# Experts' down product in three fp32r passes, three experts' weights held instead of four, and square roots of attention as exp of half ln

### What does this kernel compute?

```python
# attention, 16 heads of 32
q, k, v = (v_ / (jnp.linalg.norm(v_, axis=-1, keepdims=True) + EPS) for v_ in (q, k, v))
scores = jnp.einsum('bhqd,bhkd->bhqk', q, k) * tau[0]          # causal, softmax
x = x + _layernorm(attention(_layernorm(x)))
# experts: E = 64, CAP = 128 tokens each, D = 512, H = 128, top 4 of 64
xb = jnp.zeros((E, CAP, Dx)).at[eid, pos].set(flat[tok], mode='drop')
h = jax.nn.silu(jnp.einsum('ecd,edh->ech', xb, Wg)) * jnp.einsum('ecd,edh->ech', xb, Wu)
yb = jnp.einsum('ech,ehd->ecd', h, Wd)                           # the down product
# every token also goes through 2 shared experts of width 512
hs = jax.nn.silu(flat @ Sg) * (flat @ Su);  out = out + hs @ Sd
x = x + _layernorm(ffn(_layernorm(x)))
```

### Which lines change?

The down product of an expert, one fp32 matmul, becomes the three passes of `mm3`. ScalarE copies the expert's down weights to fp32r (the high part), VectorE subtracts for the low part, and VectorE does both parts of the hidden values. One pair of buffers holds the split weights, and the slots for raw weights go from four to three. In attention each Sqrt becomes Ln and then Exp with scale 0.5, both from one function table. The table loads of the whole kernel are written by hand: one at the start of attention, and in the second part one before the wait of each root and of each Exp, with a load of the Silu table behind it.

```diff
--- before.py
+++ after.py
@@ -27,6 +27,7 @@
 
 P = 128
 LN_EPS = 1e-5
+LN_EXP_SET, SILU_SET, ROOT_SET = "natural_log_exp_and_others", "silu_and_others", "sqrt_and_others"
 L2_EPS = 1e-8
 TINY = 1e-30
 QK_SCALE = 64.0
@@ -246,7 +247,8 @@
         load = sem("load_att")
         w_load = [sem(f"w_load{n}") for n in range(3)]
         x_first, x_in = sem("x_first"), sem("x_in")
-        first_ve, first_root, dve_first = sem("first_ve"), sem("first_root"), sem("dve_first")
+        first_ve, first_root, dve_first, act_first = (
+            sem(n) for n in ("first_ve", "first_root", "dve_first", "act_first"))
         norm_out, x_copied, h2_stored = sem("norm_out"), sem("x_copied"), sem("h2_stored")
         consts = sem("consts")
         wt_psum, wt_hi, wt_free = sem("wt_psum"), sem("wt_hi"), sem("wt_free")
@@ -264,6 +266,7 @@
         v_ready, half_ready, sums_done, out_psum, out_read = (
             sem(n) for n in ("v_ready", "half_ready", "sums_done", "out_psum", "out_read"))
         norm_ready, tau_ready = sem("norm_ready"), sem("tau_ready")
+        act_qkv, act_v, act_ln = sem("act_qkv"), sem("act_v"), two("act_ln")
         dve_setup, dve_x, dve_qkv, dve_head, dve_att = (
             sem("dve_setup"), sem("dve_x"), sem("dve_qkv"), sem("dve_head"), sem("dve_att"))
         dve_held, pool_held, sp_held = sem("dve_held"), sem("pool_held"), sem("sp_held")
@@ -531,11 +534,18 @@
             batch(NB - 1, True)
 
         def scalar(act):
+            act.preload_act_table_set(LN_EXP_SET)
             act.sem_inc(exp_ready, 2)
+
+            def sqrt(out, x, by_ln, done, n):
+
+                act.activation(out, x, ACT.Ln).then_inc(by_ln, 1)
+                act.wait_ge(by_ln, n)
+                act.activation(out, out, ACT.Exp, scale=0.5).then_inc(done, 1)
 
             def ln_sqrt(n, b):
                 act.wait_ge(ln_ve[n], b + 1)
-                act.activation(root[:, n, :], ve[:, n, :], ACT.Sqrt).then_inc(ln_root[n], 1)
+                sqrt(root[:, n, :], ve[:, n, :], act_ln[n], ln_root[n], b + 1)
 
             def hi_part(b, t):
                 act.wait_ge(hT_psum, b * TB + t + 1)
@@ -585,7 +595,7 @@
                     if 0 <= t < TB:
                         act.wait_ge(ss_ready, 1 + b * TB + t + 1)
                         heads = slice(0, QK if t == TB - 1 else QK + HEADS)
-                        act.activation(nrm[:, heads], ss[:, heads], ACT.Sqrt).then_inc(nrm_ready, 1)
+                        sqrt(nrm[:, heads], ss[:, heads], act_qkv, nrm_ready, b * TB + t + 1)
                     if done >= 0:
                         copy_q(done)
                     if 0 <= t < TB:
@@ -596,7 +606,7 @@
                             act.copy(part_of(k, t, 0), source(t, k)).then_inc(parts_ready, 1)
                     if t == TB - 1:
                         act.wait_ge(ssv_ready, b + 1)
-                        act.activation(nrm[:, QK:], ss[:, QK:], ACT.Sqrt).then_inc(nrmv_ready, 1)
+                        sqrt(nrm[:, QK:], ss[:, QK:], act_v, nrmv_ready, b + 1)
                     if done >= 0:
                         copy_k_lo(done)
                     if w == TB // 2 and not first:
@@ -619,7 +629,7 @@
                     hi_part(b + 1, 0)
 
             act.wait_ge(first_ve, 1)
-            act.activation(root[:, 0, 0:SOON], ve[:, 0, 0:SOON], ACT.Sqrt).then_inc(first_root, 1)
+            sqrt(root[:, 0, 0:SOON], ve[:, 0, 0:SOON], act_first, first_root, 1)
             for i in range(3 * KC):
                 n, kc = divmod(i, KC)
                 if i == W_BEFORE:
@@ -1076,7 +1086,7 @@
             cell_f = rb("cell_f", [P, PICKS], F32)
 
 
-        SLOTS, XG, YS = 4, GT, 4
+        SLOTS, XG, YS = 3, GT, 4
         with ExitStack() as experts:
             eb = lambda n, s, d: experts.enter_context(nc.sbuf_tensor(n, s, d))
             w_gu = [eb(f"w_gu{s}", [P, 2, KC, F], F32) for s in range(SLOTS)]
@@ -1086,6 +1096,8 @@
             xg = [h2[:, s, :] for s in range(XG)]
             silu_e = [eb(f"silu_ex{s}", [P, P], F32) for s in range(2)]
             aT_e = [eb(f"aT_ex{s}", [P, P], F32) for s in range(2)]
+            aT_e_hi, aT_e_lo = ([eb(f"{n}{s}", [P, P], F32R) for s in range(2)] for n in ("aT_ex_hi", "aT_ex_lo"))
+            w_d_hi, w_d_lo = (eb(n, [P, C], F32R) for n in ("w_d_hi", "w_d_lo"))
 
 
         AS = 3
@@ -1125,6 +1137,7 @@
         added = sem("added")
         x_psum, xT_done, e_ready, silu_e_done, prod_e_done, y_psum, y_done = (
             sem(n) for n in ("x_psum", "xT_done", "e_ready", "silu_e_done", "prod_e_done", "y_psum", "y_done"))
+        w_d_hi_done, w_d_lo_done, a_e_hi, a_e_lo = (sem(n) for n in ("w_d_hi_done", "w_d_lo_done", "a_e_hi", "a_e_lo"))
         acc_in, beside_in, acc_out = [sem(f"acc_in{s}") for s in range(AS)], two("beside_in"), [sem(f"acc_out{s}") for s in range(AS)]
         summed, normed, out_in, out_sum, last_out = sem("summed"), sem("normed"), sem("out_in"), sem("out_sum"), sem("last_out")
         pool_setup, dve_ln, dve_route, dve_sum = sem("pool_setup_sh"), sem("dve_ln_f"), sem("dve_route"), sem("dve_sum")
@@ -1431,12 +1444,14 @@
                 last.then_inc(e_ready, 1)
 
             def expert_down(e):
-                pe.wait_ge(prod_e_done, e + 1)
+                pe.wait_ge(a_e_lo, e + 1)
+                pe.wait_ge(w_d_lo_done, e + 1)
                 if e:
                     pe.wait_ge(y_done, e)
                 else:
                     pe.wait_ge(place_read, NG)
-                pe.matmul(ps[:, BANK_Y, :], aT_e[e % 2][:], w_d[e % SLOTS][:], start=True, stop=True).then_inc(y_psum, 1)
+                mm3(pe, ps[:, BANK_Y, :], aT_e_hi[e % 2][:], aT_e_lo[e % 2][:], w_d_hi[:], w_d_lo[:],
+                    True, True).then_inc(y_psum, 1)
 
             for t in range(GT):
                 transposes(0, t)
@@ -1470,8 +1485,12 @@
                 act.copy(PARTS[n][2], raw_of(n)).then_inc(raw_hi, 1)
 
             def ln_sqrt(n):
+                if n <= 2 * LAST:
+                    act.preload_act_table_set(ROOT_SET)
                 act.wait_ge(ln_ve, n + 1)
                 act.activation(root[:], ve[:], ACT.Sqrt).then_inc(ln_root, 1)
+                if n < 2 * LAST:
+                    act.preload_act_table_set(SILU_SET)
 
             def hi_part(g, t):
                 act.wait_ge(hT_psum, g * GT + t + 1)
@@ -1519,6 +1540,12 @@
                     act.wait_ge(prod_e_done, e - 1)
                 act.activation(silu_e[e % 2][:], ps[:, BANK_GU, 0:P], ACT.Silu).then_inc(silu_e_done, 1)
 
+            def down_weights_hi(e):
+                act.wait_ge(w_in[e % SLOTS], (e // SLOTS + 1) * 3 * DMA)
+                if e:
+                    act.wait_ge(y_psum, e)
+                act.copy(w_d_hi[:], w_d[e % SLOTS][:]).then_inc(w_d_hi_done, 1)
+
             def take_y(e):
                 act.wait_ge(y_psum, e + 1)
                 if e >= YS:
@@ -1560,6 +1590,8 @@
                     copy_logits(r)
                 for r in group_at(k, EXPS):
                     top_exps(r)
+                for e in expert_at(k, 1):
+                    down_weights_hi(e)
                 for e in expert_at(k, 2):
                     gate_e(e)
                 for e in expert_at(k, 4):
@@ -1693,7 +1725,18 @@
                 dve.wait_ge(silu_e_done, e + 1)
                 if e >= 2:
                     dve.wait_ge(y_psum, e - 1)
+                    dve.wait_ge(a_e_lo, e - 1)
                 dve.tensor_tensor(aT_e[e % 2][:], ps[:, BANK_GU, P:2 * P], silu_e[e % 2][:], ALU.mult).then_inc(prod_e_done, 1)
+                dve.wait_ge(prod_e_done, e + 1)
+                dve.tensor_copy(aT_e_hi[e % 2][:], aT_e[e % 2][:]).then_inc(a_e_hi, 1)
+                dve.wait_ge(a_e_hi, e + 1)
+                dve.tensor_tensor(aT_e_lo[e % 2][:], aT_e[e % 2][:], aT_e_hi[e % 2][:].bitcast(F32), ALU.subtract
+                                  ).then_inc(a_e_lo, 1)
+
+            def down_weights_lo(e):
+                dve.wait_ge(w_d_hi_done, e + 1)
+                dve.tensor_tensor(w_d_lo[:], w_d[e % SLOTS][:], w_d_hi[:].bitcast(F32), ALU.subtract
+                                  ).then_inc(w_d_lo_done, 1)
 
             def combine(g):
 
@@ -1757,6 +1800,8 @@
                     route_places(r)
                 for e in expert_at(k, 0):
                     copy_rows(e)
+                for e in expert_at(k, 1):
+                    down_weights_lo(e)
                 for e in expert_at(k, 2):
                     products_e(e)
                 for c in sums_at(k, 0):
```

### What does the profiler show before the change?

How to read it: one execution, slowest core, us unless ns; L and a number is a source line. 1 busy time by engine, 2 the same in 40 slices (tenths; PEclk the granted TensorE clock), 3 DMA queues, 4 the chain that set the end, 5 groups by cost and what they waited for, 6 DMA issues and landing times.

```text
span 1720.3 us, 25923 instructions
## 1 busy us (share of the span) xinstructions
PE 1597.7 (93%) x9504; PEld 1083.7 (63%) x9504; DVE 872.2 (51%) x2054; ACT 809.4 (47%) x986; POOL 534.4 (31%) x573
## 2 busy tenths in 40 slices
PE   7979999899897999978987899999999999999987
PEld 6743367433574336733345677778888888888865
DVE  7856359553596635954556755662212212212356
ACT  3567745677356774576753323332222222222353
POOL 1013410234002340033325345554444444433100
PEclk9989999899998999989998999999999999999998
DMA  9300001300003000121026426344988897885697
GB/s 365 103 22 1 1 1 37 63 1 2 2 25 74 1 1 1 52 47 50 26 80 171 173 99 239 129 151 134 255 225 211 228 243 201 228 247 133 186 230 185
DMA packets 89080, 198.76 MB, mean 116 GB/s; under 512 B 13071, under 2 KB 13199, under 8 KB 87040
## 3 DMA queue, kind: packets, MB, share of 16 engines
q1 hardware_dynamic: 61440, 135.52, 23.1%
q0 software_dynamic: 27520, 61.61, 17.7%
HBM read 130.25 MB, written 77.79 MB: 121 GB/s over the span
## 4 chain that ended last, share of the span: by engine, by line
PE 73%; DVE 12%; ACT 6%; issue 5%; DMA 3%; POOL 1%; ACTq 0%; DVEq 0%; SPq 0%; POOLq 0%
PE ps_att L483 14%; PE ps_att L458 7%; PE ps_ffn L69 7%; PE ps_ffn L71 7%; PE ps_ffn L70 7%; PE ps_ffn L1428 7%; PE ps_att L69 4%; PE ps_att L71 4%; PE ps_att L70 4%; PE ps_ffn L1439 3%; PE ps_att L498 2%; ACT probs L553 2%; PE ps_att L419 2%; PE ps_ffn L1418 2%; DVE stats_f L1591 1%
## 5 line engine op out<-in xcount | busy, mean ns | idle before, releaser
L553 ACT ACTIVATE probs<-ps_att,tau_sb 128x1024 f32<-128x1024 f32 x288 | 330.8, 1200 | 116.8 <-PE ps_att L458 116.5
L357 POOL TENSOR_TENSOR probs<-probs,tri 128x256 f32<-128x256 f32 x256 | 188.9, 758 | 388.9 <-ACT probs L553 388.8
L483 PE MATMUL ps_att<-probs,v_now 128*33 128x512 f32 (+3 forms) x1536 | 286.8, 501 | 9.1 <-POOL probs L357 8.6
L879 DVE COPY sums<-ps_att 33x512 f32<-33x512 f32 x128 | 87.9, 687 | 208.7 <-PE ps_att L483 206.7
L69 PE MATMUL ps_ffn<-hT_now,weights 128*128 128x512 f32 x384 | 173.5, 452 | 15.8 <-DVE prod_sh L1626 10.2
L483 PEld LDWEIGHTS ps_att<-probs,v_now 128*33 128x33 f32 x1536 | 75.6, 112 | 168.6 <-issue 105.3
L458 PE MATMUL ps_att<-qT,kT 64*128 64x512 f16 (+3 forms) x1536 | 157.9, 334 | 21.8 <-ACT probs L553 15.1
L1256 POOL DMA_INDIRECT tok<-pair,cell x128 | 134.2, 1048 | 128.1 <-DVE cell L1683 91.5
L69 PE MATMUL ps_att<-weights,hT_hi 128*128 128x512 f32 x384 | 161.3, 420 | 6.6 <-DVE hT_lo L761 2.9
L1300 POOL DMA_INDIRECT acc<-y,tok_tab x64 | 101.9, 1592 | 208.4 <-DMA acc<-y,tok_tab 155.4
L458 PEld LDWEIGHTS ps_att<-qT,kT 64*128 64x128 f16 x1536 | 61.3, 96 | 146.8 <-issue 62.0
(11 more groups left out here) (199 smaller groups left out, 2774.1 us busy)
## 6 DMA issues: line engine op xcount, KB each, us to landing
w_gu<-in_L_ffn_Wg SPq DMA_DIRECT2D x64, 256.0 KB, 3.1
w_gu<-in_L_ffn_Wu SPq DMA_DIRECT2D x64, 256.0 KB, 3.5
w_d<-in_L_ffn_Wd SPq DMA_DIRECT2D x64, 256.0 KB, 4.6
hT<-hT_route SPq DMA_DIRECT2D x7, 2048.0 KB
hT_now<-hT POOLq DMA_DIRECT2D x7, 2048.0 KB, 10.8
out<-att POOLq DMA_DIRECT2D x16, 512.0 KB, 5.7
h<-h_sh SPq DMA_DIRECT2D x8, 1024.0 KB, 5.2
acc<-acc SPq DMA_DIRECT2D x8, 1024.0 KB, 9.4
```

The source lines that it names most:

```text
L357: last = pool.tensor_tensor(block_at, block_at, tri[:].unsqueeze(1).broadcast_to([P, 2, P]), ALU.mult)
L483: last = pe.matmul(ps[s * ODD:s * ODD + VW, BANK_SUM + f, col:col + n * P], v_now[:, slot, s, kb, :], probs_of(c, s)[:, at:at + n * P], st ...
L553: act.activation(probs[:, place_of(c), :], ps[:, at:at + 2, :].rearrange("p a b -> p (a b)"), ACT.Exp, bias=tau_sb[:, 2:3], scale=tau_sb[: ...
L879: dve.tensor_copy(sums[rows, f * BANK:(f + 1) * BANK], ps[rows, BANK_SUM + f, :]).then_inc(sums_done, 1)
```

### What were the times without the change?

| what | value |
|---|---|
| time, median of 3 runs | 1720.82 us (1720.76 to 1727.07) |
| profiled execution | 1722.03 us, span 1720.3 us |
| TensorE (matmul) busy | 1597.7 us, 93% |
| VectorE busy | 872.2 us, 51% |
| ScalarE busy | 809.4 us, 47% |
| GpSimd busy | 534.4 us, 31% |
| the chain that ended last, by engine | PE 73%, DVE 12%, ACT 6%, issue 5%, DMA 3% |
| 1400 to 1500 us: PE busy, DVE, ACT | 99.06, 26.47, 25.16 us |
| 1400 to 1500 us: granted clock, DMA share | 1.00, 0.82 |
| 100 to 200 us: PE busy, granted clock | 89.23 us, 0.91 |

### What happened to the run time?

Run time went down by 0.89%.

The changed kernel takes 1711.59 us (median of 10 runs, 1701.86 to 1715.34) beside 1725.4 us for the kernel before on the same chip. The medians are 13.8 us apart; the ratio over all runs is 0.9911, 95% interval 0.9888 to 0.9935, about 15 us faster. Its ten times lie in two groups, four from 1701.9 to 1704.7 us and six from 1711.5 to 1715.3 us; the profiled execution (1711.53 us) belongs to the upper one. The kernel before was profiled at 1722.03 us, near the low end of its own times (1720.7 to 1727.1 us), so the two profiles are 10.5 us apart and not 15.

The account below looks back on a forecast made before the run. The prediction took TensorE to bound the kernel while the routed experts run. It summed 1720.8 - 10.2 (down product) + 2 (stalls) - 3 (loads before exponentials) - 6 (layernorm roots) to about 1704 us, range 1696 to 1714.

Parts of the forecast that it names:

- the down product loses 0.16 us for each of 64 experts, less 2 us of stalls: Routed experts: three passes take 0.70 us against 0.86 us, about 10.2 us less in all, with 2 us allowed for stalls.
- The chain Silu, product, copy, subtraction: Before each down product: split hidden values ready in 1.2 us, within two ticks of 1.4 us, so it nearly always fits.
- one load gone before the first exponentials of each batch, 3 us in four: Attention: a 1.28 us load goes, two extra activations of 0.27 us come; 0.74 us less in each of four batches.
- the layernorm root amid the scores, 1.5 us each, 6 us: Attention: two loads, 2.56 us of ScalarE, go and an extra activation stays; 1.5 us less per batch, 6 us in four.
- the handwritten loads lie in idle time: zero: Second part of the kernel: the handwritten table loads lie mostly in idle time, so no gain was counted.
- The slots, three for four: Expert weights: three slots still leave over 12 us to load, where a landing takes 3.1 to 4.6 us.
- The rival: Expert stage: VectorE held by shared experts' products, TensorE waits 0.5 us per expert, costing 32 us, about 1734 us; slower 0.05.

### Why was the prediction right on the time, and wrong on where it came from?

The forecast was 1704 us from 1720.8 us, 17 us faster; the change brought 15 us (ratio 0.9911). The direction and the size were met because errors of both signs cancelled, and that is luck.

**The main cause.** Almost the whole gain comes from ScalarE's table loads: those that attention no longer needs, and those behind attention that stand earlier in ScalarE's order. With the roots and the table loads alone, and the down product left as it was, the kernel ran at 0.9898 of the time before, 17.5 us less. With the three-pass down product alone it ran at 0.9982, 3 us less. The profiles split the first figure into 8.7 us in attention, 7.3 us between attention and the experts and 2.6 us behind the last expert result. With the loads of the second part put behind the waits of their functions the stage between attention and the experts took 315.0 us again (315.2 us before the change, 307.9 us with the loads moved up), and the time was 0.9966 of that before. This last kernel gives away more than the old placement cost, since its loads wait where the automatic ones did not, and in its profile the adds of expert results ended late; so its 12 us are rather more than the place of the loads is worth. The other pair of profiles gives 7.3 and 2.6 us.

**Step "the down product loses 0.16 us for each of 64 experts, less 2 us of stalls": mis-sized.** The pass counts were right, but the stage of the experts became 2.5 us shorter, not 8. The chain Silu, product, copy, subtraction was forecast at 1.2 us behind the hidden product and measured 1.23 us. The window was wrong: two ticks took 1.46 us (the first pass of the first one takes 0.31 us), but they are not 1.46 us of slack. The modelled end of the hidden product's last matmul lies 0.25 us inside the first tick, and the weight load of the down product wants its operand one pass, 0.23 us, before the product. Just under 1.0 us was left. With the down product a tick later the stage was 383.3 us. Counted from the first down product to the last, the changed kernel took 393.8 us and that one 383.9 us. Of these 9.9 us, 6.9 us lie at the 32 experts with no transposes ahead of the down product (0.17 us each in the median), and 2.3 us in the step ahead of the gate and up products. Before the change it was 396.3 us; the 12.4 us from there to 383.9 us are 10.3 us of passes and 1.6 us in that same step, and the small rest is open. So the price of the passes was right, and the stalls, forecast at 2 us, were about 10 us by what the later place gives back.

**Step "one load gone before the first exponentials of each batch, 3 us in four": failed.** The row was read from the first batch and multiplied by four. In the others the load stood in idle time (it ended 0.53, 0.10 and 0.19 us ahead of the exponential), while the extra activations did stand in the chain. In total the way from the last pass for q, k and v to the first exponential became 0.5 us longer.

**Step "the layernorm root amid the scores, 1.5 us each, 6 us": right mechanism, mis-sized.** From the first to the last exponential the four batches became 11.7 us shorter. Two loads cost 2.56 us of ScalarE there, and TensorE's gaps after them, up to 1.34 us in one row, came in more than one row. Against that stand the 0.5 us of the missed step above, 1.4 us lost in the stretches of the q, k and v products and 0.7 us lost at the start. So attention ended 9.1 us sooner, against 9 forecast: right by luck. The Trainium skill, "ScalarE: Activation LUTs", "Table sets: the hidden batching unit", says that Ln and Exp share one set and need one load; the trace agrees, with a single load in all of attention, at 0.82 us.

**Step "the handwritten loads lie in idle time: zero": failed, and of the terms in the sum it is the one missed by most.** The stage between attention and the first expert gained 6.0 us. I had judged by ScalarE's busy share, which is low there. But a load placed automatically stands directly ahead of its function. Where that function's input is already there, the load makes it, and everything behind it in ScalarE's order, up to 1.28 us late. At one place the way from a copy on ScalarE to TensorE's transposes was 8.21 us with the load in it and 6.79 us without, TensorE's gap was 3.84 us and 2.40 us, and half-clock passes follow such gaps: the granted clock of that stretch was 0.84 before and 0.89 after. Most loads cost less: the 28 of this stage cost 7.3 us together in the kernel with the down product left as it was. With the loads put behind the waits of their functions the first expert came 7.1 us later again.

**What the prediction left out: the tail.** It let every microsecond of the expert stage pass to the end, and the changed kernel's profile lost 7.2 us behind the last expert result. The 64 results are added into memory one after the other, each add waiting for the landing of the last (6.47 us from add to add, against 6.26 us from result to result). The adds fall behind, and the last lands 19.3 us after the last result instead of 13.2 us. The first sums are then loaded 3.2 us behind the issue of a 2 MB transfer, in 10.8 us; before the change they were ahead of it and took 5.7 us. ScalarE waits in order, and TensorE idles 6.04 us and returns at half clock. Two kernels that differ from the changed one in the adds alone, or in the adds and a later product, show it: with two chains of adds side by side the time was 1702.4 us (0.9881, against 0.9911), which is the 17.5 us of the roots and loads and the 3 us of the split added up; and with the down product a tick later as well it was 1692.6 us (0.9829), while the later product without the second chain stayed at 0.9915. The split is not the only thing that makes the adds late: in the kernel without it and with the loads behind the waits the last add landed 19.3 us behind the last result too.

The changed kernel's ten times lie in two groups. That the upper one (six of ten) is the one with late adds is shown for one profiled execution and fits the four close times with two chains (1701.4 to 1703.6 us), but no profile of the lower group exists, and with the product a tick later an execution with late adds was among the faster of its kernel. Why single adds take up to 12 us to land (5.2 us in the median) stays open. The slots, three for four, were never seen to cost anything: in the changed kernel's trace TensorE never waits for expert weights, and ScalarE's copy of them waited once, for 0.2 us; but they were not tried alone.

**The rival** (the split chain late at every down product, 0.5 us each, 1734 us) had the right mechanism and the wrong size: TensorE lost 0.17 us in the median, at half of the experts.

### What carries over to other kernels?

Write a table load right behind the last function that used the other table, where the engine is idle, and not directly ahead of the function that needs it: what counts is whether the load stands between a result that is ready and the work that TensorE waits for, and not how busy the engine is. Worst is a load behind its function's wait. When you ask whether a new operand comes in time, count to the weight load, a pass ahead of the product, and not from the modelled end of the last matmul; and read a row that is to be multiplied by the number of batches in more than one batch. Before a gain on the busiest engine is booked, look for a serial chain of transfers beside it with nearly the same period: it can take over when the engine gets faster, and sometimes on a small shift alone.

### What did the runs show of the hardware that was not expected?

- The table loads follow and precede other activations with 0.02 us between: two loads and a root took 2.8 us together in the kernel before. The Trainium skill, "ScalarE: Activation LUTs", "What ACT_TABLE_LOAD costs", gives 1283 ns for the load, which every trace here shows. With a drain it gives 2.66 us for a switch, which none shows: here a switch costs 1.28 us, and the measurement decides.
- Automatic table loads began within 0.02 us of the end of ScalarE's previous instruction, ahead of the last wait of their function, at every one of the 39 places behind attention in the kernel before.
- In the changed kernel accumulating indirect transfers of 128 rows of 2 KB took 4.5 to 12.0 us from issue to landing. The order of two transfer requests 3 us apart (1 MB first before the change, 2 MB first after it) went with a time to landing of the 1 MB of 5.7 and of 10.8 us.
- A 128x128 by 128x512 product in fp32 holds TensorE for 0.86 us and each fp32r pass for 0.23 us, at the full clock.
